# Moving the router, Q, K, V and a variance to other slots of an attention pipeline

## The edit

Two router units and six parts of Q, K and V move one slot on, which puts V1's second part in the slot of C0. ScalarE's exponential of the router follows by a slot, and VectorE's choice and marking of experts too. The weights go from slot 6 to 13, the next x's variance from slot 9 to 12, and the first half of the next mask from slot 11 to 6. On the SyncE queue both halves of the mask are now issued ahead of a transfer of x that they followed before.

```diff
-UNIT_AT = {"L0": 0, "M0": 1, "Q1": 2, "K1": 4, "V0": 6, "V1": 8, "C0": 10, "C1": 11, "R0": 12, "Z0": 14, "Z1": 15, "Z2": 16,
+UNIT_AT = {"L0": 1, "M0": 2, "Q1": 3, "K1": 5, "V0": 7, "V1": 9, "C0": 10, "C1": 11, "R0": 12, "Z0": 14, "Z1": 15, "Z2": 16,
            "Z3": 17, "P0": 18, "P1": 19, "Q0": 22, "K0": 24, "X0": 29, "X1": 30}
...
-ACT_AT = {"exp": 5}
-DVE_AT = {"choose": 3, "mark": 4, "weigh": 6, "place": 14, "stat": 8, "var": 9, "bias0": 11, "bias1": 16, "gate": 19,
+ACT_AT = {"exp": 6}
+DVE_AT = {"choose": 4, "mark": 5, "weigh": 13, "place": 14, "stat": 8, "var": 12, "bias0": 6, "bias1": 16, "gate": 19,
           "x1": 20, "stat2": 21, "var2": 23}
...
                 if pre:
 
+                    sp.wait_ge(s_bias, B * 2)
+                    sp.dma_start(adj_i[:, :, :], (adj_t[B] if isinstance(B, int) else
+                                 adj_t[bass.ds(B, 1)].rearrange("o p i n -> p (o i) n"))[:, 0:2]).then_inc(s_adj, 16)
+
                     if not isinstance(B, int) or B > 0:
                         sp.wait_ge(g_full, unit(b - 1, "P1") + 1)
                         sp.wait_ge(s_xnst, B * 16)
                         sp.dma_start(xn[:, :, :], x_t[bass.ds(B, 1)].rearrange("o p i d -> p (o i) d")
                                      if not isinstance(B, int) else x_t[B]).then_inc(s_x, 16)
-
-                    sp.wait_ge(s_bias, B * 2)
-                    sp.dma_start(adj_i[:, :, :], (adj_t[B] if isinstance(B, int) else
-                                 adj_t[bass.ds(B, 1)].rearrange("o p i n -> p (o i) n"))[:, 0:2]).then_inc(s_adj, 16)
...
                 if pre:
+                    sp.wait_ge(s_bias, B * 2 + 1)
+                    sp.dma_start(adj_i[:, :, :], (adj_t[B] if isinstance(B, int) else
+                                 adj_t[bass.ds(B, 1)].rearrange("o p i n -> p (o i) n"))[:, 2:4]).then_inc(s_adj, 16)
                     if not first(b):
                         sp.wait_ge(s_xn, B * NT + NT)
                         sp.dma_start(xn_t[B] if isinstance(B, int) else
                                      xn_t[bass.ds(B, 1)].rearrange("o p i d -> p (o i) d"),
                                      xn[:, :, :]).then_inc(s_xnst, 16)
-                    sp.wait_ge(s_bias, B * 2 + 1)
-                    sp.dma_start(adj_i[:, :, :], (adj_t[B] if isinstance(B, int) else
-                                 adj_t[bass.ds(B, 1)].rearrange("o p i n -> p (o i) n"))[:, 2:4]).then_inc(s_adj, 16)
```

## The computation

```python
def reference(x, adj, Wq, Wk, Wv, Wg, bg, router_w, ...):      # x (16, 512, 256), adj (16, 512, 512)
    def gnn(x):                                                # 8 heads of 32
        q, k, v = ((x @ W.T).reshape(b, n, NH, DK) for W in (Wq, Wk, Wv))
        scores = jnp.einsum('bqhd,bkhd->bhqk', q, k) / jnp.sqrt(jnp.float32(DK))
        attn = jax.nn.softmax(jnp.where((adj != 0)[:, None], scores, -jnp.inf), axis=-1)
        c = jnp.einsum('bhqk,bkhd->bqhd', attn, v).reshape(b, n, h)
        gate = jax.nn.sigmoid(jnp.concatenate([c, x], axis=2) @ Wg.T + bg)
        return gate * x + (1.0 - gate) * c
    def ffn(x):                                                # 8 experts, top 2, and a shared one
        w, idx = jax.lax.top_k(jax.nn.softmax(flat @ router_w, axis=-1), 2)
        w = w / jnp.sum(w, axis=-1, keepdims=True)
        ...
        return out + jax.nn.silu(flat @ Sg) * (flat @ Su) @ Sd
    x = x + gnn(_layernorm(x))
    return x + ffn(_layernorm(x))
```

## Where the time went without the edit

| what | value |
|---|---|
| time, median of 3 runs | 1964.78 us (1959.07 to 1971.29) |
| the profiled execution's own time, and its span | 1966.12 us, 1964.0 us |
| TensorE matmul busy | 1775.3 us (90%) |
| VectorE busy | 1290.1 us (66%) |
| ScalarE busy | 1108.0 us (56%) |
| GpSimd busy | 673.3 us (34%) |
| DMA, mean over the span | 137 GB/s |

### Its profile

One profiled execution on the slowest core, in us unless ns is written; L12 is line 12 of the kernel. 1 busy time (PEld: TensorE's weight loads), 2 busy tenths in 40 slices (PEclk: granted clock), 3 DMA queues, 4 the chain that ended last, 5 costly groups with the idle time before them and its releaser, 6 DMA issues. The chain is left out here.

```text
span 1964.0 us, 36029 instructions
## 1 busy us (share of the span) xinstructions
PE 1775.3 (90%) x12613; PEld 1479.6 (75%) x12613; DVE 1290.1 (66%) x3155; ACT 1108.0 (56%) x2509; POOL 673.3 (34%) x512
## 2 busy tenths in 40 slices
PE   5898889888898888988889996999999999999997
PEld 4676666667676676766668884888989898988986
DVE  5577667666676676766645562466777777778773
ACT  4787778777787777877743331323344444444442
POOL 1025343244433444333412105002434334343434
PEclk8999999999999999999899996999999999999998
DMA  5344454444554445544333324335555655555553
GB/s 153 113 141 117 143 162 136 137 122 136 162 147 133 121 130 162 156 135 130 108 100 105 129 83 155 97 119 190 149 169 151 164 158 156 156 157 156 156 151 38
DMA packets 141329, 269.19 MB, mean 137 GB/s; under 512 B 15456, under 2 KB 92640, under 8 KB 136160
## 3 DMA queue, kind: packets, MB, share of 16 engines
q1 hardware_dynamic: 112608, 226.19, 37.5%
q0 software_dynamic: 28128, 39.93, 9.5%
q10 hardware_dynamic: 416, 0.79, 0.2%
HBM read 141.99 MB, written 74.52 MB: 110 GB/s over the span
## 5 line engine op out<-in xcount | busy, mean ns | idle before, releaser
L836 DVE CUSTOM_DVE_ANT_0 pf<-bank,bias_q 128x512 f32<-128x512 f32 x512 | 349.2, 687 | 290.0 <-PE bank L480 213.1
L1196 POOL DMA_INDIRECT out_x<-yb,ix x142 | 245.8, 1731 | 499.7 <-ACT yb L1414 407.1
L609 ACT ACTIVATE pf<-pf,nmax 128x512 f32<-128x512 f32 x512 | 371.5, 726 | 58.0 <-DVE nmax L836 57.5
L490 PE MATMUL bank<-ident,pf 128*128 128x128 f32 x2048 | 322.1, 281 | 71.0 <-ACT pt L597 37.6
L1426 ACT ACTIVATE ah<-am 128x512 fp32r<-128x512 f32 (+1 forms) x220 | 133.1, 605 | 439.4 <-DVE am L1494 436.4
L490 PEld LDWEIGHTS bank<-ident,pf 128*128 128x128 f32 x2048 | 260.5, 145 | 127.6 <-issue 81.3
L1325 PE MATMUL bank<-xh,wh 128*128 128x512 f32 (+1 forms) x880 | 337.6, 384 | 5.5 <-issue 4.5
L1327 PE MATMUL bank<-xh,wl 128*128 128x512 f32 (+1 forms) x880 | 336.1, 382 | 3.5 <-issue 3.5
L1326 PE MATMUL bank<-xl,wh 128*128 128x512 f32 (+1 forms) x880 | 336.0, 382 | 2.1 <-issue 2.1
L597 ACT ACTIVATE pt<-bank 128x512 f32<-128x512 f32 x512 | 304.7, 595 | 20.3 <-PE bank L490 20.0
L480 PE MATMUL bank<-stack 96*128 96x512 f32 x512 | 240.7, 471 | 53.0 <-DVE nmax L836 27.1
(11 more groups left out here) (213 smaller groups left out, 3221.0 us busy)
## 6 DMA issues: line engine op xcount, KB each, us to landing
raw<-in_w_all SPq DMA_DIRECT2D x39, 1536.0 KB, 6.9
stack<-qk SPq DMA_DIRECT2D x378, 128.0 KB, 2.4
xb<-xg_dram SPq DMA_DIRECT2D x32, 520.0 KB
adj_i<-in_adj SPq DMA_DIRECT2D x32, 512.0 KB
xn<-in_x SPq DMA_DIRECT2D x16, 512.0 KB, 5.3
xn_dram<-xn SPq DMA_DIRECT2D x16, 512.0 KB
xp<-in_x SPq DMA_DIRECT2D x16, 512.0 KB, 6.6
xnp<-xn_dram SPq DMA_DIRECT2D x16, 512.0 KB, 7.5
```

What stands on the lines that cost most here:

```text
L490: last = pe.transpose(T[ep % 2][:, P * kt:P * kt + P], pf[ep % RING][:, P * kt:P * kt + P], ident[:, :])
L609: act.activation(pf[i][:, :], pf[i][:, :], ACT.Exp, bias=nmax[:, i:i + 1], scale=-1.0, accum_out=den[:, g, tq, j:j + 1]).then_inc(p_exp, 1)
L836: dve.tensor_tensor_reduce(pf[r][:, :], S[p % 2][:, :], bias_q[1 - par][:, tq, :], -SCALE, -3.0 * MASKED, ALU.add, ALU.min, nmax[:, r:r + ...
L1196: pool.indirect_dma_start(out=out, out_offset=bass.IndirectOffsetOnAxis(ap=ix[n % RING][:, i:i + 1], axis=0), in_=yb[s][:, i, :], in_offse ...
```

## On the chip

The edit saved 2.0% of the run time.

The changed kernel takes 1923.46 us (median, 1917.3 to 1933.39) against 1961.02 us for the kernel before in the same series: a ratio of 0.9803, 95% interval 0.9778 to 0.9828. The prediction was 1942 us, from 1964.78. The direction was right; the gain is 38 us where the prediction had 23 (from 1964.78).

What follows compares the result with a forecast made beforehand. In the attention half no engine is full throughout; hand-offs through two score banks make a few long slots set a batch's length. 0.9 + 0.4 + 1.0 - 0.7 = 1.6 us a batch, times 15: predicted 1942 us, between 1905 and 1978.

Steps and rivals of the forecast that it cites:

- The variance's own wait: Slot 9: moving the variance out removes the score product's 0.92 us wait for VectorE; gain about 0.9 us a batch.
- the hiding: Slot 12: GpSimd waits for the variance and TensorE has a 1.93 us weighted sum, so the variance should be hidden.
- The mask: Mask halves loaded earlier: 0.4 us a batch from VectorE's 0.87 us wait, 1.0 us from the stall of slots 17 to 20.
- The stall term: Slots 17 to 20: if DMA traffic is behind the long stall, moving the mask's 512 KB away may return 1 us a batch.
- The term of 0.4 us for VectorE's wait: Second mask half no longer queues behind x's store; VectorE's 0.87 us wait goes, TensorE gains perhaps half.
- The router and Q: Fourth head's scores: Q's first part no longer fills the time before their DMA wait (0.37 us); loss of 0.7 us a batch.
- The feared side: Later normalised x: its store runs into the scatter, stall grows 2 us a batch, about 1985 us; slower had 0.17.

## Looking back

### Why the direction was right and the size was not

Slots are counted here from one of VectorE's reductions of scores to the next, and their times are means over batches 2 to 14.

**The main cause.** The gain comes from the variance's move, and most of it from what that move does to the scatter, not from the wait in slot 9. With the variance alone moved the kernel took 1916.85 us, a ratio of 0.9774 (0.9747 to 0.9801), against 0.9803 for the whole change. While GpSimd scatters a batch's rows, TensorE's results reach the other engines late, up to 4.9 us after the matmul's modelled end, where score products outside the scatter are signalled within 0.02 us; in the kernel before the last late signals come 1.2 to 1.5 us after the last scatter is issued. With it slots 16 to 20 of the kernel before take 15.92 us, where batch 1, which has no scatter, takes 9.83. Held back to slot 21, in one run, the scatter leaves slots 17 to 20 at 7.29 us in place of 13.45, and 4.80 us turn up in slots 21 to 31. After the change slots 16 to 20 take 13.63 us: 2.29 of the 3.42 us that a batch loses, and 13 such batches make 44.5 of the 47.7 us between the two profiled executions.

**Why the scatter costs less after.** Against the slots it starts later: at slot 15.92 in place of 15.31. In us after the batch's start it hardly moves (27.72 in place of 27.46). Before, GpSimd had x normalised early and waited 1.71 us for the row indices; now the normalisation fills that wait:

```profile
...
616.64 1.09 POOL L923 DMA_INDIRECT xg_dram<-xn,idx  x1 [0.17 <-issue]
...
```

What is earlier is the work: slots 7 to 15 are 1.09 us shorter. So the late results meet other work. In one batch of the kernel before, TensorE stood idle 1.41 us (and 3.20 us at 661.34), and did slot 20's weighted sum (L511) behind the scatter, whose last issue ended at 658.83:

```profile
...
656.84 0.63 PE L490 MATMUL bank<-ident,pf 128*128 128x128 f32 x4 [1.41 <-issue]
...
662.35 3.64 PE L511 MATMUL bank<-pt,v 128*32 128x256 f32 x32
...
```

In the same batch after the change that sum is under way before the last issue ends (626.66). It starts at 624.84, behind transposes that waited 1.07 us, and goes on in pieces to 628.74:

```profile
...
626.60 1.10 PE L511 MATMUL bank<-pt,v 128*32 128x256 f32 x5 [0.27 <-issue]
628.06 0.68 PE L511 MATMUL bank<-pt,v 128*32 128x256 f32 x6 [0.35 <-issue]
...
```

It is no faster there (3.90 us against 3.64), but it is done 2.1 us after the last issue's end, where before it was done 7.2 us after it. The lateness itself stays: after the change the longest for a score product is 4.8 us, against 4.7 before.

That a later start is enough was shown directly: with nothing moved but the scatter, held until VectorE had done slot 16's tile, the kernel took 1925.09 us, a ratio of 0.9802 (0.9769 to 0.9834), and slots 16 to 20 took 13.63 us, with slots 7 to 15 no shorter (16.65 us). There the scatter started 3.1 us later after the batch's start too (30.57); that the whole change, which hardly moves it in us, gains by the same route is argued from the rows above.

**The clock is part of it.** Each line: stretch, length, busy us of PE, PEld, DVE, ACT and POOL with counts, granted clock, DMA share, GB/s. Before, batches 2 to 14 and the 6 us from 660 us on; then after, batches 2 to 14:

```profile
...
134.83:923.66 788.83, 690.68 (x5863) 542.27 (x5863) 537.39 (x1678) 603.39 (x1470) 319.36 (x260) 0.95 0.49 140
...
660.00:666.00 6.00, 4.67 (x37) 2.15 (x37) 4.18 (x7) 4.65 (x11) 0.00 (x0) 0.50 0.10 34
...
```

```profile
...
130.76:875.09 744.33, 682.50 (x5865) 533.68 (x5864) 524.45 (x1678) 601.84 (x1470) 319.93 (x260) 0.99 0.51 148
...
```

Over the 6 us from 660 us on TensorE was granted 0.50, its 1.2 GHz level; it had stood idle from 658.1 to 661.3 us. At that level the weighted sum took 3.64 us, where the one of slot 12 takes 1.93 at 2.4 GHz. After the change the 12 us around the same sum are granted the full clock:

```profile
...
622.00:628.00 6.00, 4.27 (x40) 2.26 (x39) 2.30 (x5) 2.25 (x6) 3.75 (x4) 1.00 0.32 114
628.00:634.00 6.00, 5.51 (x35) 4.02 (x36) 5.74 (x14) 5.94 (x15) 0.00 (x0) 1.00 0.25 87
...
```

Over slots 16 to 20 the mean granted clock rose from 0.83 to 0.95. No run separates the clock, but the batches of the two traces bound it. Before, all 13 fell to 1.2 GHz for a part of these slots: eight had a mean of 0.79 there and took 16.50 us, five had 0.89 and took 14.99. After, nine kept 1.00 and took 13.37 us, three had 0.88 and took 13.90, and one had 0.78 and took 15.21. So at a like clock the change takes 1.1 to 1.3 us, and I estimate that the rest of the 2.29, about half, goes with the clock, which falls less often now that TensorE waits less.

**The variance's own wait: right but for the hiding.** The prediction said that the variance's last addition, 1.38 us beside GpSimd, holds the scores in slot 9, put 0.9 us on it, and had the variance hidden in slot 12. The addition takes 0.17 us after, and slot 9 fell from 2.30 to 1.20 us, but slot 12 took nearly all of that back (2.10 to 3.16), so it was not hidden. With the variance alone moved slot 9 fell to 0.60 us, slot 12 grew to 3.10, and slots 7 to 15 lost 0.70 us, the net of the term of 0.9. Before, the addition ended at 640.60 us, together with GpSimd's own (638.21 to 640.56). The Trainium skill's page "SBUF — State Buffer" (section "SBUF: two separate sides") says that GpSimd shares a pair of ports with those VectorE instructions that run in a two-port mode or, against a GpSimd instruction that reads SBUF, have two inputs there, and that one instruction holds it whole while the other blocks. The trace agrees: 1.38 us beside GpSimd's addition, 0.17 without; and when GpSimd's addition was moved beside another small VectorE addition, that one took 1.91 us.

**The mask: wrong.** The prediction put 0.4 us on the earlier load and 1.0 us on the DMA traffic that leaves the long wait, together 1.4 of the 2.3 us a batch that it expected to gain. With the mask alone moved the kernel took 1961.0 us, a ratio of 0.9989 (0.9974 to 1.0004). The traffic was over before the wait grew long: from 651.5 us on only the scatter and one block of instructions moved. This is the step that failed. The stall term was a guess on the cause (1.0 us, if DMA traffic was behind the wait); slots 16 to 20 gave 2.29, by another cause, the scatter. The term of 0.4 us for VectorE's wait measured nothing in the kernel's time. The trace before already held the control: batch 1, without a scatter, has no such stall. The mask's move has one use beside the variance: with the variance alone VectorE waits 4.31 us for the mask in slot 16 in the batch shown, and in the whole change it does not. That wait cost nothing in sum, since it fell into the scatter; in batch 1 of that run, which has none, slots 16 to 20 grew from 9.83 to 11.30 us.

**The router and Q: wrong.** The prediction had a loss of 0.7 us a batch, since Q's first part no longer fills a wait for the heads' DMA. That wait did grow (0.37 to 0.95 us in the batches shown), yet slots 0 to 6 took 12.39 us in place of 12.43. With these units alone moved the kernel took 1952.77 us, a ratio of 0.9955 (0.9928 to 0.9982): a small gain. The parts do not add up (2.3, 0.1 and 0.4% against 2.0% for the whole), likely since they draw on the same stall; that is not shown.

**The feared side: the opposite.** The prediction's way to a slower kernel was that a later x lets its store run into the scatter, so that the stall grows by 2 us a batch. The scatter itself makes the stall, and starting it later against the slots was most of the gain. That the time came out on the forecast's side is in part luck: of its sum only the variance's term stands, and most of the gain comes from a cause that the prediction did not have.

**What stays open.** Why TensorE's results are late during a scatter: whether by GpSimd's issuing or by the DMA of the rows was not tried. In all 13 batches before, the late signals were released 1.2 to 1.5 us after the last issue had ended, and 0.1 to 0.4 us after the end of the scatter's last DMA packet, which points to the DMA and does not prove it. Nor is the best place of the scatter known. Later starts than the whole change's slot 15.92 (13.63 us in slots 16 to 20) brought little more there: 13.55 us at slot 16.08 and 13.63 at slot 16.71.

### What to carry to other kernels

When an engine waits for something that the trace does not name, look for a stretch of the same trace that has all of the work but one suspect; here batch 1, which has no scatter, pointed at the scatter before any run. A wait that belongs to a fixed activity beside the pipeline is moved by moving that activity against the slots, and its price depends on which work it meets. Test the parts of a change alone: one of three parts did it all, and their gains did not add. When idle time ahead of TensorE goes, read its granted clock too: part of the gain can be the clock that no longer falls.

### What the hardware showed that was not expected

TensorE's semaphores came up to 4.9 us late while GpSimd issued eight scatters of 128 rows each (about 1.3 us apart, 10 us in all), from 651.5 us on with next to no other DMA moving. In the batch shown, the signals of five groups of matmuls that had ended from 655.19 to 658.13 us were released within 0.2 us, from 660.08 to 660.27, and 16 signals of the scatter's own landings came from 660.12 to 660.28; the scatter's last packet had ended at 659.92. ScalarE did not show it: its exponential that ended at 657.39 us was signalled at 657.40.
